# Recommendation tower on one core: load order of the prologue, split of the pair reads, and order of layer 1's products

### Which function is being tuned?

```python
e = jnp.stack([tbl_f[ids[:, f]] for f in range(26)], axis=1)      # 2048 x 26 x 128, f32
sd = jnp.einsum('bfd,bd->bf', e, dense)                           # each embedding with dense
ss = jnp.einsum('bfd,bgd->bfg', e, e)                             # each pair of embeddings
pairs = ss[:, iu, ju]                                             # upper triangle, 325 pairs
z = jnp.concatenate([dense, sd, pairs], axis=1)
h = jnp.concatenate([z, dense], axis=1)                           # 607 columns
h = jnp.maximum(h @ W_top1 + b_top1, 0.0)                         # 512
h = jnp.maximum(h @ W_top2 + b_top2, 0.0)                         # 256
y = h @ W_top3
```

### What was edited?

- Prologue, SyncE: identifiers (`rows`) are loaded ahead of the raw tables, the dense rows behind the first three raw tables; the second group's inputs come two tables later.
- Prologue, ScalarE: the load of W1 is asked for after the fifth table and not after the second; W2 is rounded before the last picked copy. VectorE splits W1 by pieces, with W2 between them, and GpSimd's gathers into the third tile wait for those pieces.
- Each group: ScalarE copies two picked units (before: one) and then asks for five of the sixteen pair reads (before: eight), SyncE for eleven; in the last group each asks for eight, as before.
- Layer 1: all products with zT_hi first, in both output banks, and then those with zT_lo (before: bank by bank).
- The writes to `squares` carry 28 rows and not 27 (the 28th is never read).

```diff
@@ -45,7 +45,9 @@
 PAIR = 2
 TILE_COLS = 64
 PROWS = PAIR * SLOTS
-ROWS = TILE_COLS + PROWS
+
+SQROWS = SLOTS + 1
+ROWS = TILE_COLS + SLOTS + SQROWS
 UNIT_P = 8
 VOCAB = [1000, 1000, 12500, 1250, 125000, 1250, 1250, 1000, 12500, 1000, 12500, 1000, 12500,
          1000, 1000, 12500, 1000, 12500, 1000, 1000, 12500, 1250, 12500, 1000, 1000, 1000]
@@ -83,6 +85,8 @@
 M1, M2 = H1 // P, H2 // P
 RING = 3
 STAGE = 3
+
+WEIGHTS_AFTER = 4
 
 ETILES = 3
 ROWRING = 6
@@ -205,6 +209,7 @@
         lo_ready = sem("lo_ready")
         w1d_sum = sem("w1d_sum")
         w1_hi_ready = sem("w1_hi_ready")
+        w1_done = sem("w1_done")
         w1_ready = sem("w1_ready")
         w2_hi_ready = sem("w2_hi_ready")
         w2_ready = sem("w2_ready")
@@ -263,7 +268,7 @@
             for j in columns:
                 t, k = divmod(j, PAIR)
                 r0 = TILE_COLS * t + SLOTS * k
-                eng.dma_start(squares[g % 2, j, :, :, :], G[r0:r0 + SLOTS, SLOTS * k:SLOTS * (k + 1), :]
+                eng.dma_start(squares[g % 2, j, :, :, :], G[r0:r0 + SQROWS, SLOTS * k:SLOTS * (k + 1), :]
                               ).then_inc(squares_written, 16)
 
         def read_pairs(eng, g, reads):
@@ -281,9 +286,13 @@
                               cells[cell:cell + (SLOTS + 1) * (n - 1) + 1:SLOTS + 1, :, :]
                               ).then_inc(z_loaded, 16)
 
-        def act_helps(g):
-
-            return True
+        def act_reads(g):
+
+            return READS[1::2] if g + 1 == NGROUP else READS[2::3]
+
+        def sync_reads(g):
+
+            return [read for read in READS if read not in act_reads(g)]
 
         def et_slots(u):
             t, (s, n) = u // NT, TRUNS[u % NT]
@@ -296,13 +305,18 @@
 
         @block.sync
         def _(sync):
-            def load_gather_inputs(g):
+            def load_idx(g):
                 if g >= 2:
 
                     wait_full(sync, "T", g - 2, 2 * NT - 1)
                 sync.dma_start(idx_sb[g % 2][:, :, :],
                                idx[g * TILES:(g + 1) * TILES, :, :].rearrange("t p f -> p t f")
                                ).then_inc(idx_loaded[g % 2], 16)
+
+            def load_dense(g):
+                if g >= 2:
+
+                    wait_full(sync, "T", g - 2, 2 * NT - 1)
                 sync.dma_start(dense_sb[g % 2][:, :, :],
                                dense[g * TILES:(g + 1) * TILES, :, :].rearrange("t p d -> p t d")
                                ).then_inc(dense_loaded[g % 2], 16)
@@ -322,12 +336,22 @@
                 sync.dma_start(raw[:, n % STAGE, :], picked_tables[n].rearrange("(p c) d -> p (c d)", c=VC)
                                ).then_inc(raw_loaded[n % STAGE], 16)
 
-            load_gather_inputs(0)
-            for n in range(NX):
+            load_idx(0)
+            load_rows(0, 0)
+            load_raw(0)
+            load_rows(0, 1)
+            load_raw(1)
+            load_rows(0, 2)
+            load_rows(0, 3)
+            load_raw(2)
+            load_dense(0)
+            for n in range(STAGE, NX):
+                if n + 1 < NX:
+                    load_rows(0, n + 1)
                 load_raw(n)
-                load_rows(0, n)
-                if n == STAGE - 1:
-                    load_gather_inputs(1)
+                if n == STAGE + 1:
+                    load_idx(1)
+                    load_dense(1)
             sync.wait_ge(lo_ready, NX - STAGE + 1)
             sync.dma_start(w2_raw, w2.rearrange("(c p) m -> p c m", p=P)).then_inc(w2_loaded, 16)
             sync.wait_ge(lo_ready, NX - STAGE + 2)
@@ -341,9 +365,10 @@
             load_next_rows(range(NX, 2 * NX - 1))
             for g in range(NGROUP):
                 if g + 2 < NGROUP:
-                    load_gather_inputs(g + 2)
-                write_squares(sync, g, (0, 1) if act_helps(g) else range(NJ))
-                read_pairs(sync, g, READS[0::2] if act_helps(g) else READS)
+                    load_idx(g + 2)
+                    load_dense(g + 2)
+                write_squares(sync, g, (0, 1))
+                read_pairs(sync, g, sync_reads(g))
                 load_next_rows(range(NX * (g + 2) - 1, NX * (g + 3) - 1))
             sync.wait_ge(y_stored, NGROUP * 16)
 
@@ -355,10 +380,12 @@
                 pool.wait_ge(idx_loaded[h], g // 2 * 16 + 16)
                 for t in range(TILES):
                     tile = TILES * g + t
-                    if tile == ETILES - 1:
-
-                        pool.wait_ge(w1_ready, 1)
                     for run, (s, n) in enumerate(TRUNS):
+                        if tile == ETILES - 1:
+
+                            pool.wait_ge(w1_done, min((s + n - 2) // (H1 // D) + 1, len(CHUNK)))
+                            if (s + n - 2) // (H1 // D) == len(CHUNK):
+                                pool.wait_ge(w1_ready, 1)
                         if tile >= ETILES:
 
                             og, ot = divmod(tile - ETILES, TILES)
@@ -439,14 +466,13 @@
             def layer1(g):
 
                 pe.wait_ge(z_hi_ready, g + 1)
+                for m in range(M1):
+                    for c, n in enumerate(CHUNK):
+                        for w in (w1p_hi, w1p_lo):
+                            nc.tensor.matmul(l1_out(m), w[0:n, c, m * P:(m + 1) * P], zT_hi[0:n, c, :],
+                                             start=False, stop=False)
+                pe.wait_ge(z_lo_ready, g + 1)
                 for u in (0, 1):
-                    for m in (2 * u, 2 * u + 1):
-                        for c, n in enumerate(CHUNK):
-                            for w in (w1p_hi, w1p_lo):
-                                nc.tensor.matmul(l1_out(m), w[0:n, c, m * P:(m + 1) * P], zT_hi[0:n, c, :],
-                                                 start=False, stop=False)
-                    if u == 0:
-                        pe.wait_ge(z_lo_ready, g + 1)
                     for m in (2 * u, 2 * u + 1):
                         for c, n in enumerate(CHUNK):
                             last = nc.tensor.matmul(l1_out(m), w1p_hi[0:n, c, m * P:(m + 1) * P], zT_lo[0:n, c, :],
@@ -575,14 +601,12 @@
                 nc.scalar.activation(xT_hi[:, :].rearrange("d (j p) -> d j p", j=NJ),
                                      ET[:, :, :, 0].rearrange("d p j -> d j p"), ACT.Copy).then_inc(x_hi_ready, 1)
                 copy_gram(g, range(4, GUNITS))
-                if act_helps(g):
-                    write_squares(act, g, (2, 3))
+                write_squares(act, g, (2, 3))
                 if more:
                     copy_picked(g + 1, 0)
-                if act_helps(g):
-                    read_pairs(act, g, READS[1::2])
-                if more:
                     copy_picked(g + 1, 1)
+                read_pairs(act, g, act_reads(g))
+                if more:
                     copy_picked(g + 1, 2)
                     copy_rows(g + 1, range(NT))
 
@@ -630,7 +654,7 @@
             for n in range(NX):
                 act.wait_ge(raw_loaded[n % STAGE], 16 * (n // STAGE + 1))
                 nc.scalar.activation(table_hi[:, n, :], raw[:, n % STAGE, :], ACT.Copy).then_inc(hi_ready, 1)
-                if n == 1:
+                if n == WEIGHTS_AFTER:
                     act.dma_start(w1p_raw[:, :, :], w1p.rearrange("(c p) m -> p c m", p=P)).then_inc(w1a_loaded, 16)
                     act.dma_start(w1a_raw, w1a).then_inc(w1a_loaded, 16)
                 if n == NX - 2:
@@ -643,12 +667,12 @@
                         copy_picked(0, unit)
                 if n > 0:
                     copy_rows(0, PROLOGUE_T[n - 1])
+            act.wait_ge(w2_loaded, 16)
+            nc.scalar.activation(w2_hi[:, :, :], w2_raw, ACT.Copy).then_inc(w2_hi_ready, 1)
             copy_picked(0, NPU - 1)
             copy_rows(0, PROLOGUE_T[NX - 1])
             act.wait_ge(w1d_sum, 1)
             nc.scalar.activation(w1d_hi[:, :], w1a_raw, ACT.Copy).then_inc(w1_hi_ready, 1)
-            act.wait_ge(w2_loaded, 16)
-            nc.scalar.activation(w2_hi[:, :, :], w2_raw, ACT.Copy).then_inc(w2_hi_ready, 1)
             act.wait_ge(w2_ready, 1)
             act.wait_ge(lo_ready, NX)
             for g in range(NGROUP):
@@ -740,15 +764,21 @@
                 nc.vector.tensor_tensor(table_lo[:, n, :], raw[:, n % STAGE, :],
                                         table_hi[:, n, :].bitcast(F32), op=ALU.subtract).then_inc(lo_ready, 1)
 
+            def low_w1(c):
+
+                nc.vector.tensor_tensor(w1p_lo[:, c, :], w1p_raw[:, c, :], w1p_hi[:, c, :].bitcast(F32),
+                                        op=ALU.subtract).then_inc(w1_done, 1)
+
+            dve.wait_ge(w1_hi_ready, 1)
+            low_w1(0)
+            dve.wait_ge(w2_hi_ready, 1)
+            nc.vector.tensor_tensor(w2_lo[:, :, :], w2_raw, w2_hi[:, :, :].bitcast(F32),
+                                    op=ALU.subtract).then_inc(w2_ready, 1)
             dve.wait_ge(w1a_loaded, 16 * 2)
             dve.wait_ge(w1b_loaded, 16)
```

(18 more changed lines are left out.)

### What did one profiled run look like?

One profiled execution on the slowest core, in us unless ns is written; L12 is line 12 of the kernel. 1 busy time (PEld: TensorE's weight loads), 2 busy tenths in 40 slices (PEclk: granted clock), 3 DMA queues, 4 the chain that ended last, 5 costly groups with the idle time before them and its releaser, 6 DMA issues.

```text
span 373.6 us, 10305 instructions
## 1 busy us (share of the span) xinstructions
PE 327.7 (88%) x4194; PEld 311.6 (83%) x4194; DVE 261.8 (70%) x743; ACT 144.7 (39%) x246; POOL 247.5 (66%) x260
## 2 busy tenths in 40 slices
PE   0667687989999999999999999999999999999446
PEld 0556577989899989999998989998999999897445
DVE  1979979886679658878679667966787867933012
ACT  2336453052525354243505253434425251525203
POOL 5777517777777777777777777777777777771000
PEclk9989999999999999999999999999999999999959
DMA  7977745564254534553354535673466324410210
GB/s 185 302 255 226 208 75 119 153 129 97 76 166 117 124 87 121 146 117 86 87 162 118 108 83 161 121 127 79 109 162 115 93 73 147 101 51 24 82 39 0
DMA packets 41366, 45.13 MB, mean 121 GB/s; under 512 B 21504, under 2 KB 34440, under 8 KB 41320
## 3 DMA queue, kind: packets, MB, share of 16 engines
q1 hardware_dynamic: 25832, 22.35, 26.0%
q0 software_dynamic: 8192, 16.79, 16.9%
q10 hardware_dynamic: 7296, 5.34, 5.1%
HBM read 38.47 MB, written 5.98 MB: 119 GB/s over the span
## 4 chain that ended last, share of the span: by engine, by line
PE 61%; DVE 13%; DMA 13%; ACT 6%; ACTq 4%; issue 2%; SPq 1%; DVEq 0%
PE bank_E L385 25%; PE bank_G L422 14%; DVE onehot L667 8%; DMA squares<-shared 8%; PE bank_H L446 4%; DMA rows<-in_rows 4%; PE bank_T L404 4%; ACTq L280 4%; PE bank_H L452 3%; ACT ET L550 3%; DVE table_lo L740 2%; PE bank_H L404 2%; PE bank_H L468 2%; PE bank_G L468 2%; DVE zT_lo L697 1%
## 5 line engine op out<-in xcount | busy, mean ns | idle before, releaser
L367 POOL DMA_INDIRECT E<-in_tbl,idx x256 | 247.3, 966 | 90.5 <-issue 76.5
L667 DVE TENSOR_SCALAR onehot<-rows,vid 128x256 fp32r<-128x256 int32 x640 | 199.5, 384 | 28.5 <-PE bank_E L385 19.5
L385 PE MATMUL bank_E<-onehot,table_hi 128*128 128x256 f32 x640 | 160.8, 290 | 23.6 <-DVE table_lo L740 23.0
L385 PE MATMUL bank_E<-onehot,table_lo 128*128 128x256 f32 x640 | 158.0, 286 | 0.0
L385 PEld LDWEIGHTS bank_E<-onehot,table_hi 128*128 128x128 f32 x640 | 124.4, 194 | 25.1 <-DVE table_lo L740 24.5
L385 PEld LDWEIGHTS bank_E<-onehot,table_lo 128*128 128x128 f32 x640 | 124.8, 195 | 0.4 <-issue 0.4
L550 ACT ACTIVATE ET<-bank_E 128x512 f32<-128x512 f32 x40 | 31.9, 816 | 112.5 <-PE bank_E L385 79.5
L422 PEld LDWEIGHTS bank_G<-ET 128*54 128x54 f32 x2048 | 53.9, 130 | 7.7 <-issue 4.3
L422 PE MATMUL bank_G<-ET 128*54 128x54 f32 x2048 | 56.9, 214 | 3.7 <-DVE ET L674 2.3
L563 ACT ACTIVATE shared<-bank_G 118x432 f32<-118x432 f32 x64 | 33.9, 531 | 33.2 <-PE bank_G L422 24.9
L446 PE MATMUL bank_H<-zT_hi,w1p_hi 128*128 128x256 f32 (+1 forms) x96 | 24.5, 292 | 10.5 <-ACT zT_hi L590 10.5
(11 more groups left out here) (61 smaller groups left out, 278.3 us busy)
## 6 DMA issues: line engine op xcount, KB each, us to landing
rows<-in_rows SPq DMA_DIRECT2D x80, 128.0 KB, 3.9
shared<-in_tbl SPq DMA_DIRECT2D x10, 512.0 KB, 5.0
E<-in_tbl,idx POOLq DMA_INDIRECT x256
squares<-shared ACTq DMA_DIRECT2D x16, 182.2 KB
squares<-shared SPq DMA_DIRECT2D x16, 182.2 KB
zT<-squares SPq DMA_DIRECT2D x48, 26.0 KB
zT<-squares ACTq DMA_DIRECT2D x40, 26.0 KB
dense<-in_dense SPq DMA_DIRECT2D x8, 128.0 KB, 3.0
```

Source lines behind the costliest of these rows:

```text
L367: pool.indirect_dma_start(out=E[:, tile % ETILES, table, :], out_offset=None, in_=gathered_tables[table], in_offset=bass.IndirectOffsetOnA ...
L385: last = nc.tensor.matmul(bank[bank_of(("PICK", g, unit))][:, half * GROUP:(half + 1) * GROUP], part[:, k, c * D:(c + 1) * D], onehot[:, n ...
L667: last = nc.vector.tensor_scalar(onehot[:, n % RING, c, :], rows_sb[n % ROWRING][:, :], vid[:, c:c + 1], None, op0=ALU.is_equal)
```

### How fast was the old version?

| | us |
|---|---|
| time, median of 3 (lowest, highest) | 377.81 (373.42, 378.29) |
| the profiled execution: its own time | 375.44 |
| the profiled execution: its span | 373.6 |
| PE (TensorE matmul) busy | 327.7 (88%) |
| PEld (TensorE weight load) busy | 311.6 (83%) |
| DVE (VectorE) busy | 261.8 (70%) |
| POOL (GpSimd) busy | 247.5 (66%) |
| ACT (ScalarE) busy | 144.7 (39%) |

### What did the forecast say?

VectorE was taken to pace the prologue, while TensorE is almost without gaps in the groups. From 377.8 us, minus 6.5 (prologue), minus 2.5 (groups) and zero for the tail gave 368.8, say 369 us, range 363 to 375.

### Did it help?

Faster: a run takes 0.72% less time than it did.

The kernel after takes 373.15 us (median of 20 runs, 371.13 to 375.04), the kernel before 378.06 us (median of 20 runs, 372.93 to 381.76). The ratio of the two is 0.9928, 95% interval 0.9902 to 0.9954: faster by 0.7%, where 2.3% was forecast. The ratio leaves disturbed executions out, which is why it is nearer to one than the two medians are.

What follows compares the result with a forecast made beforehand.

Steps and rivals of the forecast that it cites:

- a prologue shorter by 6.5 us: Prologue, paced by VectorE: 8.2 us of its waits saved, 1.7 us given back for raw tables, so minus 6.5 us.
- groups shorter by 2.5 us in sum: All groups: waits for ScalarE's row copies (3.7 us) and zT_lo (0.9 us) are all there is; minus 2.5 us.
- a tail of the same length: Tail: 0.8 us more for the later first output bank, about 0.8 us less for 28-row writes: zero.
- layer 1's order was counted as free in the groups: Groups: the zT_lo wait (0.9 us) counted as winnable; the later first output bank was charged only in the tail.
- the estimate of 0.8 us more: Tail: all high products first fills the first output bank later, estimated at 0.8 us more.
- The 28-row writes were to give 0.8 us: Tail: 28-row writes may spread better, about 0.8 us less.
- not 4: Prologue: about 4 of the 6.6 us VectorE waits for identifier rows before its first onehot would be saved.
- The wait for the fourth identifiers (2.2 us): Prologue: VectorE's other 2.2 us of waiting for identifier rows, counted as saved.
- 1.7 us had been set aside: Prologue: 1.7 us given back because raw tables must arrive through engines full from 5 to 20 us.
- the wait for the weights: Prologue: 2.0 us counted as saved of VectorE's 2.2 us wait for ScalarE's rounding of the weights.
- The later load of W1: Prologue: the big W1 load goes four tables later, part of the new order counted at 8.2 us before the give-back.
- the wait that the split of the reads was to shorten: Groups: TensorE's 3.7 us wait for ScalarE's row copies; five requests take about 2.5 us, eight 3.94 us; copies begin little sooner.

### Why was the prediction wrong?

The forecast was 369 us, 2.3% faster, by a prologue shorter by 6.5 us, groups shorter by 2.5 us in sum and a tail of the same length. The kernel took 373.15 us against 378.06 us, 0.7% faster by the ratio of 0.9928. The direction was right and the size was not.

**The step that failed first: layer 1's order was counted as free in the groups.** In the groups the forecast looked only at the wait that the new order removes (for zT_lo, 0.9 us in all) and not at what the first output bank feeds. All 24 products with zT_hi ahead of those with zT_lo fill that bank 0.9 us later (first relu at 3.73 us from the first product, before 2.82 us). The rest of the way goes through VectorE, which works through its list in order: low part of the hidden layer, then a onehot for a later group (2.5 us), then the steps that feed layer 3. In one group of the kernel after, the first of these steps has its input at 208.86 us and starts at 210.02 us, behind the onehot that began at 207.52 us. The Trainium skill says the same of the engine ("PSUM — Partial Sum Buffer", section "Engine vs sequencer instructions": ScalarE's, VectorE's and GpSimd's queues are strict FIFO); this trace agrees. Before, the input of layer 3 was done 0.2 us before TensorE used it, so there was no slack. Now TensorE waits 0.9 us there in each of six groups, 5.2 us in all. In the seventh group, which has no such onehot in its list, layer 3 does not wait.

**This is the main cause, shown three ways.** With layer 1's order put back and all else as changed the kernel takes 368.71 us, ratio to before 0.9821 (0.9767 to 0.9874), and the wait is gone: the order costs 4.4 us by the medians. The profiles account for this: groups of 40.9 us and not 40.3 us (0.55 us, six times) and 1.1 us more ahead of layer 2 in the tail. With the order alone in the old kernel the same 5.2 us appear and the ratio is 1.02 (1.0061 to 1.0339), part of which is a gather that landed 3.0 us late in its profile. With the order kept and VectorE's onehot moved behind the steps that feed layer 3 the wait is gone as well, at 368.32 us. The third run also suggests what the order is worth where the path behind it has room: groups of 39.9 us against 40.3 us with the old order, and 11.0 us from the first product of layer 1 to layer 3 against about 11.4 us. (The old order with the onehot moved was not run.) So of the 0.9 us of waiting some 0.4 us is a saving that was not collected, and the rest is loss.

The wait for zT_lo was also larger than its row. In seven groups of the kernel before, the first product with zT_lo starts 0.31 to 0.69 us after the product ahead of it, where products else start 0.12 us apart: 2.3 us in sum, of which the row of waits shows 0.9 us, since it counts only what lies behind the modelled end of the product ahead (0.28 us from its start).

**Tail: the estimate of 0.8 us more was too low, and no part of it was paid back.** TensorE waits 1.4 us ahead of layer 2 in the last group, against 0.3 us with the old order, since there is no pick in between to fill the time. The 28-row writes were to give 0.8 us; no run shows that, as the last group's writes take 5.31 us on the chain of waits, before 5.35 us. In the profile of the kernel after, the last layer 1 to layer 3 took 12.6 us (355.62 to 368.23), before 9.9 us (360.41 to 370.32); most of the difference beyond the layer 2 wait is the clock: 13 more products went at the slow pace, about 1.3 us. After some 10 us without work the granted clock is 0.50, the lower level, and products go every 0.21 us and not every 0.12 us. Windows of the kernel before (from:to, length, busy times, granted clock, DMA share, GB/s):

```profile
363.00:364.00 1.00, 1.00 (x8) 1.00 (x8) 0.00 (x0) 0.00 (x0) 0.00 (x0) 0.69 0.00 0
364.00:365.00 1.00, 1.00 (x10) 1.00 (x10) 0.00 (x0) 0.72 (x2) 0.00 (x0) 1.00 0.00 0
```

Windows of the kernel after:

```profile
360.00:361.00 1.00, 1.00 (x7) 1.00 (x6) 0.00 (x0) 0.00 (x0) 0.00 (x0) 0.50 0.00 0
361.00:362.00 1.00, 1.00 (x8) 1.00 (x8) 0.00 (x0) 0.00 (x0) 0.00 (x0) 0.66 0.00 0
```

Before, products went 0.12 us apart again 3.3 us after the first slow one; here after 6.1 us, so that all 24 with zT_hi were slow. This does not go by the order: in the other runs it took 5.3 to 6.3 us with the old order and 3.8 to 6.5 us with the new one. The Trainium skill says that the number of slow matmuls differs between runs of one kernel ("TensorE: Matmul & The Clock Gate", Part 1); no run here shows it for one and the same kernel, as each was profiled once, but the spread among these near relatives agrees.

**Prologue: right in kind, too large in size.** 6.5 us were forecast; the new prologue alone gives 2.9 us (373.37 us, ratio 0.9923). VectorE's first onehot starts 2.8 us sooner (5.71 against 8.47 us), not 4. The wait for the fourth identifiers (2.2 us) is gone, but the third and fourth raw tables now make VectorE wait 1.1 and 1.4 us, for which 1.7 us had been set aside; the last table_lo starts 1.9 us sooner (44.00 against 45.92 us). With the wait for the weights gone, VectorE's first onehot for the second group starts 3.9 us sooner (49.45 against 53.38 us): this is what the prologue was worth on VectorE. In the profile of the prologue alone, gathers that landed late took a part of it, 2.4 us in the first group. The later load of W1 is no part of the gain that these runs show: with it put back to the second table the kernel takes 373.62 us, against 373.15 us.

**Groups: the wait that the split of the reads was to shorten fell, and the groups hardly gained.** The forecast took 2.5 us off the groups. TensorE's wait for the row copies did fall, from 3.7 us to between 1.1 and 1.4 us in each run that has the split. But the six groups between the first pair products of the second and of the last one took, with layer 1 in its old order, 244.5 us before, 244.9 us with the split alone, 243.0 us with the new prologue alone and 242.7 us with both (one profile each). That is 1.7 us less, of which the split gave 0.3 us on top of the new prologue. Alone it gave nothing (ratio 1.0044); its profile has 1.0 us for a gather and 0.6 us more for zT_lo in place of the 2.3 us.

The measured times differ by more: 368.71 us (1.8% faster than before) with both, 373.37 us (0.8%) with the prologue alone. In the profiles most of this lies ahead of the second group, which starts at 90.0 us with both and at 93.7 us with the prologue alone, where two late gathers cost TensorE 5.3 us. From 46 to 52 us the DMA engines show a share of 1.00 to 1.04 there, and of 0.39 to 0.91 with both. Whether the split has a part in that stays open.

So without the new order of layer 1 the rest of the change gave 1.8%, where 2.3% was forecast for the whole; the reordering, counted at next to nothing, took over half of that back.

### What carries over to other kernels?

When products are reordered so that a late operand is waited for later, look at the output bank that fills later as well, and follow it through every engine to the next matmul that needs it: the wait saved is one term, the slack of that path is the other. An in-order engine carries unrelated work (here a 2.5 us onehot) in the middle of such a path; moving that work behind it costs two lines and gave back 4.8 us by the medians (373.15 to 368.32). A row of waits can fall without the time falling with it (here 2.3 us of waiting for row copies, and 0.3 us in six groups), and a stall can be larger than its row (2.3 us against 0.9 us for zT_lo). So compare the period of the groups and the starts of the products as well as the rows of waits.

### What did the runs show of the hardware that was not expected?

After the idle stretch of about 10 us ahead of the last layer 1, the time from the first matmul at the lower clock (0.50) until products went 0.12 us apart again was 3.3 us (360.41 to 363.72 us) in the kernel before and 6.3 us (353.81 to 360.16 us) with layer 1's order put back, with TensorE working through without a gap in both. Over the eight profiles it lies between 3.3 and 6.5 us. At 0.21 us and not 0.12 us for each product, 3 us more of this is about 1.3 us of time, so a single profile of such a tail is uncertain by 1 us or more.

One megabyte more of weights ahead of the raw tables, in a stretch where the DMA engines show a busy share of 0.9 and more, did not delay the tables' rounding (waits of 2.3 against 2.4 us). From 15 to 20 us the engines moved 350 GB/s with it and 295 GB/s without, at shares of 1.03 and 1.01: a share near one was no proof that bytes were the limit.

GpSimd's gathers, each of 128 rows of 512 bytes, start 1.25 us apart in every run (0.94 us busy, 0.30 us between). The 32 of a group are then 40.0 us by this estimate, so that groups of 39.9 us leave it no slack. In the run with the onehot moved TensorE waits for gathers three times, 3.3 us in all and 1.3 us of it in the later groups; in the kernel after it does not wait for them. That GpSimd is the next limit was not tried.
